# One pool of 18 cells for streamed, kept and row-sum blocks, with more split products

**Profiler page.** One profiled execution on the slowest core, in us unless ns is written; L12 is line 12 of the kernel. 1 busy time (PEld: TensorE's weight loads), 2 busy tenths in 40 slices (PEclk: granted clock), 3 DMA queues, 4 the chain that ended last, 5 costly groups with the idle time before them and its releaser, 6 DMA issues. The chain is left out here.

```text
span 994.9 us, 8830 instructions
## 1 busy us (share of the span) xinstructions
PE 891.2 (90%) x2640; PEld 476.6 (48%) x2640; DVE 735.9 (74%) x1073; ACT 379.5 (38%) x648; POOL 43.1 (4%) x40
## 2 busy tenths in 40 slices
PE   0097897898997999999999999999999999999995
PEld 0043343343443444444454565656565666767552
DVE  4565577687775867849598898989896996966586
ACT  3442432423334232240435253443423554633354
POOL 0000000000000000000000000000000000000132
PEclk9999898998999999999999999999999999999998
DMA  9999999999999999999999999899889787859672
GB/s 364 417 413 418 415 413 416 418 413 416 415 417 415 416 416 416 417 416 411 416 375 406 367 407 404 340 409 376 357 321 374 304 327 299 346 217 422 247 273 77
DMA packets 69599, 370.80 MB, mean 373 GB/s; under 512 B 7728, under 2 KB 7856, under 8 KB 35504
## 3 DMA queue, kind: packets, MB, share of 16 engines
q1 hardware_dynamic: 69552, 370.24, 92.6%
HBM read 366.02 MB, written 4.19 MB: 372 GB/s over the span
## 5 line engine op out<-in xcount | busy, mean ns | idle before, releaser
L732 PE MATMUL prod<-stream,scaled 128*128 128x512 f32 x704 | 317.2, 599 | 16.4 <-DMA stream<-adj_t 16.4
L623 ACT ACTIVATE natural<-natural 128x1024 f32<-128x1024 f32 (+1 forms) x184 | 172.2, 936 | 354.3 <-DMA natural<-adj_n 349.3
L732 PE MATMUL resident<-stream,scaled 128*128 128x512 f32 x496 | 229.3, 609 | 24.3 <-DMA stream<-adj_t 24.3
L732 PEld LDWEIGHTS prod<-stream,scaled 128*128 128x128 f32 x704 | 133.4, 192 | 175.9 <-issue 169.4
L809 DVE TENSOR_TENSOR pair_sum<-stream 128x1024 f32<-128x1024 f32 x126 | 154.0, 1222 | 70.5 <-DMA stream<-adj_t 68.0
L648 ACT ACTIVATE hi<-stream 128x1024 fp32r<-128x1024 f32 x110 | 113.1, 1054 | 154.5 <-DMA stream<-adj_t 71.4
L732 PEld LDWEIGHTS resident<-stream,scaled 128*128 128x128 f32 x496 | 93.7, 194 | 141.0 <-issue 104.5
L838 DVE TENSOR_TENSOR out_acc<-prod,out_acc 128x512 f32<-128x512 f32 x140 | 96.0, 687 | 74.3 <-PE prod L732 61.5
L856 DVE TENSOR_TENSOR stream_lo<-stream,hi 128x1024 fp32r<-128x1024 f32 x110 | 131.7, 1218 | 20.5 <-ACT hi L648 20.4
L817 DVE TENSOR_TENSOR quad_sum<-pair_sum 128x512 f32<-128x512 f32 x161 | 111.5, 693 | 17.6 <-DVE row_acc_mid L789 0.9
L732 PE MATMUL prod<-cache,scaled 128*128 128x512 f32 x200 | 89.9, 601 | 3.6 <-ACT scaled L633 3.6
(11 more groups left out here) (53 smaller groups left out, 624.2 us busy)
## 6 DMA issues: line engine op xcount, KB each, us to landing
stream<-adj_t SPq DMA_DIRECT2D x211, 1024.0 KB, 11.2
natural<-adj_n SPq DMA_DIRECT2D x132, 512.0 KB, 9.6
cache<-adj_t SPq DMA_DIRECT2D x51, 1024.0 KB, 10.2
natural<-adj_n SPq DMA_DIRECT2D x52, 256.0 KB, 11.1
xt<-x_t SPq DMA_DIRECT2D x16, 256.0 KB, 10.8
cache<-x_n SPq DMA_DIRECT2D x4, 1024.0 KB, 10.7
out<-cache SPq DMA_DIRECT2D x16, 256.0 KB, 3.3
w_sb<-weight SPq DMA_DIRECT2D x1, 64.0 KB, 2.0
```

The costliest lines, as they stand in the source:

```text
L623: nc.scalar.activation(piece, piece, ACT.Copy, accum_out=far_parts[:, b, n // B:n // B + 1])\
L732: ins = nc.tensor.matmul(target, scaled[:, k % 2, b, :], chunk[:, b, :], start=begin and b == 0, stop=end and b == B - 1)
```

**Old kernel.**

| what | before |
|---|---|
| device time, median of 3 (lowest to highest) | 997.85 us (997.16 to 998.27) |
| profiled execution: its time, its span | 996.82 us, 994.9 us |
| TensorE (PE) busy | 891.2 us (90%) |
| VectorE (DVE) busy | 735.9 us (74%) |
| ScalarE (ACT) busy | 379.5 us (38%) |
| DMA moved, mean rate | 370.80 MB, 373 GB/s |
| TensorE's waits for streamed blocks, whole span | 40.7 us, 20 waits |
| TensorE's wait for the first row sum, ahead of step 0 | 40.0 us, 1 wait |
| streamed loads of 1024 KB | 211 |
| kept loads of 1024 KB | 51 |
| far pieces of 512 KB and of 256 KB | 132 and 52 |

**Task.**

```python
def _layernorm(x, axis=-1, eps=1e-05):
    m = jnp.mean(x, axis=axis, keepdims=True)
    v = jnp.var(x, axis=axis, keepdims=True)
    return (x - m) / jnp.sqrt(v + eps)

def reference(x, adj, L0_gnn_weight):      # x [8192, 128], adj [8192, 8192], weight [128, 128], f32
    degree = jnp.sum(adj, axis=1)
    d_is = degree ** (-0.5)
    normalized_adj = d_is[:, None] * adj * d_is[None, :]
    support = x @ weight
    out = normalized_adj @ support
    return _layernorm(x + out, axis=-1)
```

**Change tried.** Ring buffers, kept slots and piece buffers become one list of 18 cells of 8 KB per partition, each load taking the cell that is expected to be free first; the load order is fixed as before. How many blocks right of the diagonal are kept is a table (49 kept chunks in all, 51 before), row 0 sums 7 extra blocks on VectorE in the place of 6, and every far piece is 1 MiB from its own packed array (80 pieces, 79 MiB in 184 pieces before). At one point of step 10 three cells are retired and become buffers for the rounded halves. The high and low parts of the scaled support get a second buffer. Splits begin at step 5 instead of 7, and there are 86 in place of 68.

```diff
-RING = 7
-KEPT_SLOTS = 8
-NATURAL = 4
-FAR_W = 2
-STREAM_LEAD = 3
-KEPT_DUE, KEPT_STEP = 6, 0.5
-PIECE_DUE, PIECE_STEP = 12, 0.5
+CELLS = 18
+FAR_W = 4
+NEAR = (4, 3, 3, 3, 2, 3, 1, 3, 2, 3, 1, 1, 1, 2, 1, 0)
+RETIRED = 3
+RETIRE_AT = (10, 5)
+STREAM_LEAD = 2.5
+KEPT_DUE, KEPT_STEP = 7, 0
+PIECE_DUE, PIECE_STEP = 12, 0.7
...
-EXTRA = 6
+EXTRA = 7
...
+STORE_LAG = 12
...
-FIRST_SPLIT = 7
-SPLITS = {7: 4, 8: 8, 9: 7, 10: 8, 11: 7, 12: 8, 13: 12, 14: 11, 15: 3}
-SPLIT_AT = {k: [2 + 12 * n // count for n in range(count)] for k, count in SPLITS.items()}
-HALVES_FROM = [FIRST_SPLIT] * 4 + [12] * 4 + [11] * 2
-def near(r):
-    return 3 if r % 2 else 2
+FIRST_SPLIT = 5
+SPLITS = {5: 4, 6: 3, 7: 5, 8: 6, 9: 8, 10: 10, 11: 9, 12: 9, 13: 14, 14: 14, 15: 4}
+SPLIT_AT = {k: [2 + 14 * n // count for n in range(count)] for k, count in SPLITS.items()}
+ACC_HALVES = 6
+HALVES_FROM = [2 * n + 1 for n in range(ACC_HALVES)] + [12] * H * RETIRED
...
 def kept(r):
-    return range(r, min(S, r + near(r) + 1))
+    return range(r, min(S, r + NEAR[r] + 1))
...
 def far_pieces(r):
-    first = r + near(r) + 1 + (EXTRA if r == 0 else 0)
-    blocks = range(first, S)
-    pieces = []
-    for block in range(0, S, FAR_W):
-        inside = [j for j in blocks if block <= j < block + FAR_W]
-        if inside:
-            pieces += [(inside[0], len(inside), b) for b in range(B)]
-    return pieces
+    first = kept(r)[-1] + 1 + (EXTRA if r == 0 else 0)
+    pieces, group = [], 0
+    while first < S:
+        blocks = next(w for w in (4, 2, 1) if first + w <= S)
+        together = FAR_W // blocks
+        pieces += [(first, blocks, b, together, group) for b in range(0, B, together)]
+        first, group = first + blocks, group + 1
+    return pieces
...
+def cell_places():
+    places, inside, retired = {}, [[] for _ in range(CELLS)], []
+    for load in CELLED:
+        free = sorted((over(cell[-1]) if cell else -2 * S, c) for c, cell in enumerate(inside) if c not in retired)
+        if load == ("stream", *RETIRE_AT):
+            retired += [c for _, c in free[:RETIRED]]
+            free = free[RETIRED:]
+        at = free[0][1]
+        places[load] = (at, len(inside[at]), inside[at][-1] if inside[at] else None)
+        inside[at].append(load)
+    return places, [(c, inside[c][-1]) for c in retired]
...
-        s_hi = sb("s_hi", [P, B, F], F32R)
-        s_lo = sb("s_lo", [P, B, F], F32R)
+        s_hi = sb("s_hi", [P, 2, B, F], F32R)
+        s_lo = sb("s_lo", [P, 2, B, F], F32R)
...
             def load_piece(z):
-                if z >= NATURAL:
-                    sp.wait_ge(natural_summed, z - NATURAL + 1)
-                r, first, blocks, b = PIECES[z]
-                at = first % FAR_W * C
-                sp.dma_start(natural[:, z % NATURAL, 0:blocks * C],
-                             adj_n[r, first // FAR_W, b, :, at:at + blocks * C])\
-                    .then_inc(natural_loaded[z % NATURAL], 16)
+                piece, loaded = begin_cell(("piece", z))
+                sp.dma_start(piece, adj_far[z]).then_inc(loaded, 16)
...
-                if r > FIRST_SPLIT:
-
-                    act.wait_ge(chunk_multiplied, multiplied(r - 1, SPLIT_AT[r - 1][-1]))
                 act.wait_ge(scaled_ready, B * (r + 1))
-                nc.scalar.activation(s_hi[:, :, :], scaled[:, r % 2, :, :], ACT.Copy)\
+                nc.scalar.activation(s_hi[:, r % 2, :, :], scaled[:, r % 2, :, :], ACT.Copy)\
                     .then_inc(s_hi_ready, 1)
```

More of the change, by code:

```diff
@@ L35 @@
 RESULTS = 4
+STORE_LAG = 12
 XG = 4
-FIRST_SPLIT = 7
-SPLITS = {7: 4, 8: 8, 9: 7, 10: 8, 11: 7, 12: 8, 13: 12, 14: 11, 15: 3}
-SPLIT_AT = {k: [2 + 12 * n // count for n in range(count)] for k, count in SPLITS.items()}
-HALVES_FROM = [FIRST_SPLIT] * 4 + [12] * 4 + [11] * 2
-def near(r):
-    return 3 if r % 2 else 2
+FIRST_SPLIT = 5
[3 more added lines that the diff above has]
+HALVES_FROM = [2 * n + 1 for n in range(ACC_HALVES)] + [12] * H * RETIRED
 def kept(r):
-    return range(r, min(S, r + near(r) + 1))
+    return range(r, min(S, r + NEAR[r] + 1))
 def rows_of(k):
-    there = [i for i in range(k, -1, -1) if k - i <= near(i)]
+    there = [i for i in range(k, -1, -1) if k in kept(i)]
     rest = [i for i in ((k + 1 + m) % S for m in range(S)) if i not in there]
@@ L66 @@
 ROWS = [rows_of(k) for k in range(S)]
-CACHED = [sum(i <= k <= i + near(i) for i in range(S)) for k in range(S)]
+CACHED = [sum(k in kept(i) for i in range(S)) for k in range(S)]
 def is_split(k, pos):
@@ L97 @@
 PIECES = [(r, *piece) for r in range(S) for piece in FAR[r]]
+SUMMED = [sum(piece[4] for piece in PIECES[:z]) for z in range(len(PIECES) + 1)]
+GROUPS = [max([piece[4] + 1 for piece in pieces], default=0) for pieces in FAR]
 def due(load):
@@ L117, in load_order @@
     out = [("xt", 0)]
-    chunks = [("kept", 0, j) for j in kept(0)] + [("extra", 0, 1 + near(0) + n) for n in range(EXTRA)]
+    chunks = [("kept", 0, j) for j in kept(0)] + [("extra", 0, kept(0)[-1] + 1 + n) for n in range(EXTRA)]
     pieces = [("piece", z) for z in range(FAR_BEFORE[1])]
@@ L128, in load_order @@
         out.insert(out.index(("stream", LAST - 1, S - TAIL - XG + g)), ("x", g))
+    out.insert(out.index(("x", XG - 1)) + 1, ("result",))
     for p in range(S):
-        q = p + RING + 4
+        q = p + STORE_LAG
         out.insert(out.index(("stream", LAST, q)) + 1 if q < S else len(out), ("store", p))
@@ L136, with over @@
 LOADS = load_order()
[L137 to L157, removed]
+CELLED = [load for load in LOADS if load[0] not in ("xt", "store")]
+def over(load):
+    if load[0] == "stream":
+        return S * load[1] + load[2]
+    if load[0] == "kept":
+        return S * load[2] + ROWS[load[2]].index(load[1])
+    if load[0] == "extra" or load[0] == "piece" and load[1] < FAR_BEFORE[1]:
+        return -S + LOADS.index(load) / 2
+    return due(load) + 2 if load[0] == "piece" else S * S
+def cell_places():
[9 more added lines that the diff above has]
+    return places, [(c, inside[c][-1]) for c in retired]
+CELL_AT, RETIRED_CELLS = cell_places()
 def half_places():
@@ L194, in task, with freed @@
         return name
-    queues = {"SP": LOADS, "PE": []}
+    def freed(load):
+        if load is None:
+            return None
+        return ("far", load[1]) if load[0] == "piece" else ("free", *load)
+    queues = {"SP": [load for load in LOADS if load[0] != "result"], "PE": []}
     pe = queues["PE"]
@@ L204, in plan @@
         if load[0] == "x":
-            task(load, "SP", 1.0, [("free", *IDLE_AFTER)])
+            task(load, "SP", 1.0, [freed(CELL_AT[load][2])])
         if load[0] == "store":
@@ L228, in plan @@
             task(("free", *load), "none", 0.0, [("pair", *load)], 0, 0.0)
-    for z, (r, first, blocks, b) in enumerate(PIECES):
+    for z, (r, _, blocks, _, together, _) in enumerate(PIECES):
         n = z - FAR_BEFORE[r]
-        task(("piece", z), "SP", blocks / 4, [("far", z - NATURAL)] if z >= NATURAL else [])
+        task(("piece", z), "SP", 1.0, [freed(CELL_AT["piece", z][2])])
         after = [("degree", r - 1)] if n == 0 and r > 0 else []
         after += [("far", z - 1)] if z else []
-        task(("far", z), "ACT", 0.40 + 0.45 * blocks, [("piece", z)] + after,
+        task(("far", z), "ACT", together * (0.40 + 0.45 * blocks), [("piece", z)] + after,
              16.0 * (r - 1) + 11.0 * n / len(FAR[r]), 0.1)
@@ L267, in plan @@
                     _, slot, used = HALF_AT[k, pos, h]
-                    freed = [("half", *used)] if used else [HALF_FREED[slot]]
+                    if used:
+                        empty = ("half", *used)
+                    elif slot < ACC_HALVES:
+                        empty = ("parts", 2 * slot + 1)
+                    else:
+                        empty = freed(RETIRED_CELLS[(slot - ACC_HALVES) // H][1])
                     high, low = ("high", k, pos, h), ("low", k, pos, h)
-                    task(high, "ACT", 1.06, [load] + freed + highs[-1:], at - 2 + h * 0.1)
+                    task(high, "ACT", 1.06, [load, empty] + highs[-1:], at - 2 + h * 0.1)
                     summed = [("pair", *load)] if ("pair", *load) in tasks else []
@@ L276, in plan @@
                     if h == 0 and pos == SPLIT_AT[k][0]:
-                        small = [("half", k - 1, SPLIT_AT[k - 1][-1], H - 1)] if k > FIRST_SPLIT else []
-                        task(("small", k), "DVE", 0.65, [("scale", k)] + small, at - 2)
+                        task(("small", k), "DVE", 0.65, [("scale", k)], at - 2)
                         tasks["half", k, pos, h][2].append(("small", k))
@@ L295, in plan @@
                      ([("norm", pos - 2)] if pos >= 2 else []), at + 2.5)
-                stored = [("store", pos - RESULTS)] if pos >= RESULTS else []
+                stored = [("store", pos - RESULTS) if pos >= RESULTS else freed(CELL_AT["result",][2])]
                 task(("root", pos), "POOL", 1.0, [("ln", pos)])
@@ L338, in plan @@
             busy.add("DMA")
```

(157 more changed lines are left out.)

1 line of the change is left out of this document (removed).

**Estimate beforehand.** Loads were taken to bound the first 480 us, and TensorE to be busy without gaps from step 7; 7.6 + 2 + 6.9 = 16.5 us less, with 1.5 taken off for waits, gave 983 us, range 975 to 993.

**Outcome.** Faster: a run takes 2.7% less time than it did.

| what | before | after |
|---|---|---|
| device time, median (lowest to highest) | 998.06 us (997.16 to 998.51) | 970.45 us (970.01 to 971.25) |
| profiled execution: its time, its span | 996.82, 994.9 us | 970.11, 968.2 us |
| VectorE busy | 735.9 us | 773.9 us |
| DMA moved | 370.80 MB | 372.89 MB |
| TensorE's waits for streamed and kept blocks | 40.7 us | 25.0 us |

The ratio after to before is 0.9725, with a 95% interval of 0.9708 to 0.9742: 27.6 us less, where 15 were predicted.

What follows compares the result with a forecast made beforehand.

Steps and rivals of the forecast that it cites:

- One 1 MiB load costs 2.52 us: First 480 us, load-bound at 415 GB/s: 3 MiB less needed by the end of step 5 saves 7.6 us.
- the splits of steps 5 and 6 give 2: Steps 5 and 6: seven new splits let TensorE follow the loads, booked at 2 us.
- Eleven net splits from step 7 on: From step 7 on: each split saves 0.63 us on TensorE's path, 6.9 us in all.
- 1.5 for waits: Whole kernel: 1.5 us taken off the summed gain of 16.5 us to allow for waits.
- Busy without gaps: From step 7 on, before the change: TensorE is busy without gaps and DMA has slack.
- The 18 new splits add 44 us to VectorE: VectorE, already 89% busy between 600 and 700 us, gains 44 us; TensorE can wait for halves and folds.
- 5 MiB more to load late: After step 5: 5 MiB more come later, where DMA has slack; the whole kernel loads 2 MiB more.
- The strongest way to the other side: Steps 8 to 12: VectorE becomes the limit, 22 us exposed, about 1003 us; chance of slower 0.12.
- fixed orders block each other over cells: Steps 8 to 12: pieces, kept chunks and streams wait for the same cells; part of the about 1003 us case.

**Why the prediction had the direction and missed the size.**

The main cause of the gain is the new table of splits, 18 more and spread so that VectorE can serve them. (A split does one f32 product as three fp32r products: 2.80 us of TensorE for a chunk in the place of 3.43, for two subtractions of 1.22 us on VectorE.) With the old table alone put back, 68 splits that begin at step 7, the kernel took 991.75 us for 970.45: 21.3 us more, where the whole gain is 27.6. Of the 21.3, 11.3 are the 18 splits' own time; most of the rest was lost in steps 7 and 8, which took 60.5 and 54.5 us for the 54.2 and 51.6 that TensorE needs. The splits do not act by themselves: the change also keeps fewer chunks late, and it reads far pieces, the blocks loaded a second time for the row sums, in longer runs. With the old splits, the old kept counts and far pieces in 4 KB runs put back together the kernel took 996.74 us, within 0.3% of before, so the pool of cells with only its order of loads, pieces of 1 MiB and the second buffer for the support is worth nothing that could be measured; its use was not tried apart from what is kept and split in it. Nor does a run have the new splits with the old kept counts, so what they are worth without the rest is not shown.

- "One 1 MiB load costs 2.52 us, and 3 MiB less are needed by the end of step 5: 7.6 us; the splits of steps 5 and 6 give 2." Forecast by the start of step 7: 9.6 us; measured 11.6. The mechanism holds, the shares do not quite. Seven splits at 0.63 us are 4.4 of it, since TensorE, not the loads, is the limit from step 4 on: with the splits of steps 5 to 8 as before, steps 5 and 6 took 56.7 us each in the place of 54.5 and 54.8. That leaves 7.2 for the loads, their higher rate included.
- The rate was taken as fixed. It rose from 415 to 421 GB/s. With far pieces in runs of 4 KB per partition alone, in the place of 8 KB (before had 4 and 2 KB), it was 417, step 7 started 1.6 us later and the kernel took 6.0 us longer. The sum had no such term. The Trainium skill, "Perfetto Trace Analysis", section "DMA Optimizations", says that batching small transfers into larger ones (from 2 to 4 or 8 KB) can improve throughput dramatically; the trace agrees in direction, with 1.0% from 4 to 8 KB and 1.4% over the mix of before.
- "Eleven net splits from step 7 on are on TensorE's path: 6.9 us", less 1.5 for waits. This is the step that failed: where it had 5.4 us, 15.1 came from there (26.7 of the span less 11.6). The splits' own time was right, 0.63 us. Missed was that the kernel before was itself losing time there, to VectorE: step 7 took 57.0 us for the 54.2 that TensorE needs, and step 8, with 8 splits, 53.4 for 51.6. After the change both run at TensorE's need, which is 4.6 us of the gain. So waits fell, where 1.5 us had been taken off for more of them. "Busy without gaps" was read from one window, 600 to 700 us, which is behind most of the gaps: between 500 and 600 us TensorE was busy for 96.8 of 100 us, and between 495 and 615 us it waited 3.2 us for VectorE's folds. With the splits of steps 5 to 8 alone as before (none in steps 5 and 6), the kernel took 982.21 us, 11.8 more, of which the 6 missing splits explain 3.8; TensorE waited for VectorE's folds in steps 7 and 9. The last 3.6 us of the 15.1 lie in small pieces in steps 9 to 15, and their cause is open.
- "The 18 new splits add 44 us to VectorE, and TensorE can end up waiting." VectorE did rise, by 38.0 us, but little where it was full. In steps 5 and 6 it rose by 10.8 us (92.1 for 81.3), in steps 13 and 14 by 12.1 (83.8 for 71.7). In steps 9 to 12, where 6 more splits add 12 subtractions of 1.22 us, 14.6 us, it rose only by 3.5 (184.0 for 180.5). The kept table pays for them: a chunk that is not kept is read a second time and summed by ScalarE, and costs VectorE 2.6 us less. The prediction counted that table in bytes alone, as 5 MiB more to load late. With the old counts in rows 6 and 10 to 12 alone, the kernel loaded 5.2 MB less and took 979.43 us, 9.0 more, with VectorE busy 12.7 us longer and TensorE waiting for its subtractions and folds. (This edit also lets kept chunks hold cells for longer and moves the order of the products, which follows the kept table; no wait of TensorE for a load was seen between 380 and 800 us, but the effects were not run apart.) The Trainium skill, "Perfetto Trace Analysis", section "Optimizing Scalar/DVE Operations", says that when DVE is saturated it may pay to move work to ScalarE; the trace agrees, with these 9.0 us.
- "The strongest way to the other side": VectorE as the limit in steps 8 to 12, about 1003 us. It did not come, for the reason above. The wait itself is real: with the splits of steps 5 to 8 as before the kernel lost 8.0 us beyond the splits' own time, and with the late kept counts as before 9.0, and in both TensorE waited mostly for VectorE. That fixed orders block each other over cells was not tried.

The prices do not add. Put back singly, the splits, the kept counts and the 8 KB runs cost 21.3, 15.2 and 6.0 us, 42.5 in all; put back together, 26.3. Between 500 and 600 us of the changed kernel TensorE is busy all the time, VectorE 90%, and the DMA engines move 421 GB/s. That a loss on one of them then holds up the others, and so shows beyond its own time, fits these prices but is argued, not shown.

**What to carry to other kernels.**

Before a fast path that needs another engine is counted by its own saving, work out that engine's load for each stage, in the kernel before too: a stage that already takes longer than its main engine needs is lost time that a better spread gives back. A table that trades a second load for a sum on VectorE moves two resources at once, so book it in both columns. Where several resources are close to full together, as here, prices found by undoing one thing at a time can overlap, and only a run that undoes them together shows what they are jointly worth.

**What the runs showed of the hardware.**

- 1 MiB loads in runs of 8 KB per partition moved 421 GB/s between 50 and 200 us and between 400 and 600 us; with the far pieces alone in runs of 4 KB it was 416 to 418. With those 4 KB runs the kernel took 6.0 us more than 970.45, though TensorE was the limit from step 4 on.
- A short stop can cost about as much again through the clock: with the old splits TensorE stood still for 3.0 us in step 7, and the granted clock over those 10 us was 0.66, part of them at the 1.2 GHz level, then 1.00 in the next 10; the two chunks behind the stop took 10.1 us for 7.0, and the step 6.3 us more than needed. With the splits of steps 5 to 8 alone as before, a stop of 2.3 us in step 7 was followed by two chunks of 8.8 us, at a granted clock of 0.97 over the step. It did not follow every stop: 2.6 us in step 9 of that kernel, and 2.4 us in step 7 of the kernel before, left the granted clock at 1.00.
